# Channel attention with a gated FFN on 8 cores: the Exp issued one thunk later, and two weight buffers in place of three

### Which function is being tuned?

```python
xn = layernorm(x)                                   # x: 4 x 4096 x 2048
# attention among the 32 channels of 64 of each token
qkv = einsum('nlck,cki->nlci', xn.reshape(N, L, 32, 64), Wqkv) + bqkv
q, k, v = split(qkv, 3, axis=-1)
scores = einsum('nlcd,nled->nldce', q, k) / 8
ctx = einsum('nldcm,nlcd->nldm', softmax(scores), v).transpose(0, 1, 3, 2)
s = (einsum('nlck,ko->nlco', ctx, Wout) + bout).reshape(N, L, 2048)
# gated FFN, 2048 -> 8192 -> 2048, int8 weights with a scale per output
fuse = silu((xn @ w_gate) * s_gate) * ((xn @ w_up) * s_up)
g = silu((fuse @ w_down) * s_down)
return x + s * g
```

### What does the change do?

The Exp of a pair leaves `att_pair_fm(ti, i)`, which issues the product, and goes to the beginning of `att_pair_tree(ti, i)`, which sums the result. In the list of thunks `att_pair_fm(ti, i + 1)` stands between the two, and at the head of a block `att_proj(ti - 1)` does as well; `micro` steps are put in after any thunk. The third buffer of gate and up weights goes; the load of the next weight block is emitted one weight block ahead instead of two.

```diff
-        wgu3 = sb("wgu3", [128, 4096], BF16)
-        wgubf_v = [abf[:, 0:4096], abf[:, 4096:8192], wgu3[:, :]]
+        wgubf_v = [abf[:, i * 4096:(i + 1) * 4096] for i in range(2)]
...
-        sl_wgubf = [Slot(), Slot(), Slot()]
+        sl_wgubf = [Slot(), Slot()]
...
             sl_zt1.read(tE)
+            sl_E[sl0].wrote(tE)
+            sl_E[sl0 + 1].wrote(tE)
+            pair_st[(ti, i)] = (tE, ev2, sl0)
+
+        def att_pair_tree(ti, i):
+            tE, ev2, sl0 = pair_st.pop((ti, i))
             tX = P.op("scalar", lambda e, ev=ev2: e.activation(ev, ev, AF.Exp), deps=[tE])
             sl_E[sl0].wrote(tX)
             sl_E[sl0 + 1].wrote(tX)
-            pair_st[(ti, i)] = [tX, tX]
-
-        def att_pair_tree(ti, i):
-            exp_toks = pair_st.pop((ti, i))
+            exp_toks = [tX, tX]
...
         def ffnA_load(m, extra_dep):
-            slot = m % 3
+            slot = m % 2
...
             if loads:
                 micro.append(loads[0])
-                if len(loads) > 1:
-                    micro.append(loads[1])
             for u in range(len(loads)):
-                if u + 2 < len(loads):
-                    micro.append(loads[u + 2])
+                if u + 1 < len(loads):
+                    micro.append(loads[u + 1])
                 micro.extend(tts[u])
```

More of the change, by code:

```diff
@@ L273, in build_program @@
         dma_x = P.new_sem("d_x")
-        dma_wgu = [P.new_sem(f"d_wgu{i}") for i in range(3)]
+        dma_wgu = [P.new_sem(f"d_wgu{i}") for i in range(2)]
         dma_fst = [P.new_sem(f"d_fst{i}") for i in range(4)]
```

### Where does the old version spend its time?

One profiled execution on the slowest core, in us unless ns is written; L12 is line 12 of the kernel. 1 busy time (PEld: TensorE's weight loads), 2 busy tenths in 40 slices (PEclk: granted clock), 3 DMA queues, 4 the chain that ended last, 5 costly groups with the idle time before them and its releaser, 6 DMA issues.

```text
span 5742.2 us, 40659 instructions; the slowest of 8 cores (5713.4 to 5742.2 us)
## 1 busy us (share of the span) xinstructions
PE 3456.6 (60%) x13325; PEld 1354.2 (24%) x13584; DVE 4282.2 (75%) x7511; ACT 1742.4 (30%) x1537; POOL 204.3 (4%) x388
## 2 busy tenths in 40 slices
PE   3545555465645555555555464546555549898989
PEld 0112212122222222122222122212222114343433
DVE  2369999999999999999999999999999941111111
ACT  2313434333333333333333333333434310000000
POOL 0000000000000000000000000000000001111111
PEclk8777777777768777777777777768677769999999
DMA  3110100000000000000000000000000035656564
GB/s 99 35 39 22 35 22 26 23 26 24 25 28 30 20 30 27 22 26 23 27 30 26 23 26 23 26 26 31 20 29 28 7 118 188 205 185 212 187 211 168
DMA packets 184514, 341.52 MB, mean 59 GB/s; under 512 B 47472, under 2 KB 121328, under 8 KB 176112
## 3 DMA queue, kind: packets, MB, share of 16 engines
q0 software_dynamic: 51200, 218.13, 10.6%
q1 hardware_dynamic: 99312, 112.39, 6.2%
q10 hardware_dynamic: 33792, 8.39, 0.7%
HBM read 179.47 MB, written 58.72 MB: 41 GB/s over the span
## 4 chain that ended last, share of the span: by engine, by line
DVE 72%; PE 18%; issue 4%; DMA 3%; SPq 1%; ACT 1%; DVEq 0%; POOL 0%; POOLq 0%; ACTq 0%
PE pb L677 15%; DVE ctx_s L537 11%; DVE E_s L525 10%; DVE E_s L456 10%; DVE zt L473 6%; DVE Zall L496 4%; DVE zt L476 4%; DVE zt L517 3%; DVE zt L514 3%; DVE abf L618 3%; DVE zt L478 3%; DVE zt L446 2%; DVE zt L443 2%; DVE zt L480 2%; DVE Zall L486 2%
## 5 line engine op out<-in xcount | busy, mean ns | idle before, releaser
L462 ACT ACTIVATE E_s<-E_s 128x4096 bf16<-128x4096 bf16 x256 | 926.0, 3617 | 2443.0 <-DVE E_s L456 2435.9
L590 PE MATMUL pb<-xn,abf 128*128 128x512 bf16 x2632 | 1143.4, 434 | 693.7 <-ACT abf L607 687.1
L594 PE MATMUL pb<-xn,abf 128*128 128x512 bf16 x2752 | 1189.3, 432 | 184.9 <-ACT abf L612 78.1
L677 PE MATMUL pb<-xn,abf 128*128 128x512 bf16 x4014 | 940.7, 385 | 125.4 <-DMA xn<-fuse_d 65.4
L590 PE MATMUL pb<-xn,wgu 128*128 128x512 bf16 x1287 | 562.1, 437 | 360.5 <-ACT abf L607 357.3
L696 DVE SCALAR_TENSOR_TENSOR abf<-abf 128x512 bf16<-128x512 bf16 x64 | 44.3, 692 | 926.5 <-ACT abf L691 926.5
L537 DVE TENSOR_TENSOR ctx_s<-ctx_s,E_s 128x2048 bf16<-128x2048 bf16 x496 | 607.6, 1225 | 17.0
L594 PE MATMUL pb<-xn,wgu 128*128 128x512 bf16 x1344 | 583.9, 434 | 57.0 <-ACT abf L612 39.5
L590 PEld LDWEIGHTS pb<-xn,abf 128*128 128x128 bf16 x2752 | 298.3, 108 | 1267.5 <-ACT abf L607 786.0
L525 DVE TENSOR_TENSOR E_s<-zt,E_s 128x4096 bf16<-128x4096 bf16 x256 | 586.8, 2292 | 8.8
L456 DVE TENSOR_TENSOR E_s<-zt,k_sb 128x4096 bf16<-128x4096 bf16 x256 | 586.7, 2292 | 8.8
(11 more groups left out here) (60 smaller groups left out, 2550.5 us busy)
## 6 DMA issues: line engine op xcount, KB each, us to landing
abf<-wd_pk POOLq DMA_DIRECT2D x256, 512.0 KB, 3.6
abf<-wgu_pk POOLq DMA_DIRECT2D x43, 1024.0 KB, 4.6
fuse_d<-abf SPq DMA_DIRECT2D x256, 128.0 KB, 1.8
xn<-fuse_d SPq DMA_DIRECT2D x16, 2048.0 KB, 22.8
wgu<-wgu_pk POOLq DMA_DIRECT2D x21, 1024.0 KB, 4.5
af<-x_fm SPq DMA_DIRECT2D x4, 4096.0 KB, 17.4
af<-x_fm SPq DMA_DIRECT2D x64, 256.0 KB, 2.8
y_fm<-af POOLq DMA_DIRECT2D x64, 256.0 KB, 2.4
```

The lines of the kernel that those rows point to most:

```text
L462: tX = P.op("scalar", lambda e, ev=ev2: e.activation(ev, ev, AF.Exp), deps=[tE])
L590: mmg = P.op("tensor", lambda e, w=w_g, rv=rv, f=(chi == 0), l=(chi == CH - 1), b=gbank: e.matmul(pb[b][:, 0:TT], w, rv, start=f, stop=l), ...
L594: mmu = P.op("tensor", lambda e, w=w_u, rv=rv, f=(chi == 0), l=(chi == CH - 1), b=ubank: e.matmul(pb[b][:, 0:TT], w, rv, start=f, stop=l), ...
L677: mmt = P.op("tensor", lambda e, w=w, rv=rv, f=(m == 0), l=(m == M - 1), b=bank: e.matmul(pb[b][:, 0:TT], w, rv, start=f, stop=l), deps=de ...
```

### How fast was the old version?

| what | value |
|---|---|
| time, median of 3 runs (lowest to highest) | 5892.5 us (5816.05 to 5912.98) |
| the profiled execution, its own time | 5743.76 us |
| its span on the slowest core | 5742.2 us |
| VectorE busy (share of the span) | 4282.2 us (75%) |
| TensorE matmul busy | 3456.6 us (60%) |
| ScalarE busy | 1742.4 us (30%) |
| mean granted TensorE clock of that core | 0.785 |
| Exp, ScalarE, 128x4096, x256 | 926.0 us, 3617 ns each |
| gate and up weight load, 1024 KB, x43 and x21 | 4.6 and 4.5 us from issue to landing |

### What did the forecast say?

The prediction took VectorE to bound the attention stage and added a 19.7 us stall in 15 of 16 blocks, 295 us, to 5892.5 us: about 6,185 us, between 6,050 and 6,350, slower with chance 0.86.

### Did it help?

Run time went up by 3.6%.

The changed kernel took 1.0355 times the time of the kernel before, 95% interval 1.0219 to 1.0491. Its lowest execution took 5916.63 us, the lowest of before in the same series 5734.82 us: 181.8 us more, or 12.1 us for each of the 15 blocks that have a projection at their head.

A forecast was written before the change was run, and what follows sets the result against it.

The forecast's parts named there:

- Nothing to win: Attention stage, 700 to 4500 us: VectorE waited only 3.4 us in all, never for the Exp, so moving it gains next to nothing.
- Harmless in mid-block: Middle of a token block: the later Exp does no harm, as its product is finished a whole pair earlier and evictions are ready.
- The place of the stall: Start of a token block: the Exp of pair 0 falls behind four projection evictions and the following FFN unit's last eviction.
- Nothing gives it back: The 295 us of stalls on VectorE, the engine that sets the end, are not recovered anywhere.
- The two weight buffers: Losing the third weight buffer costs little: a load lands in 4.6 us; one more FFN unit stands before the projection.
- 19.7 us a block, 295 us in all: Block head: VectorE wants the Exp of pair 0 at 2520.49 us, it ends at 2540.2 us; in 15 of 16 blocks.
- The guess that the stall may grow to some 30 us: Block head: one load fewer puts one more FFN unit before the projection, which may lengthen the stall to some 30 us.

### Why was the prediction right, and where its sum was too large?

**The main cause.** VectorE sets the pace of the attention stage, and after the change it stood still at the head of 15 of the 16 token blocks, since ScalarE, which takes its work in order, could not reach the Exp that VectorE needed next: 11 to 19 us a block, 205 to 231 us in all on the cores of one execution, where the kernel before had no such wait. The Exp now stood behind the projection (four evictions on ScalarE, each of which waits for the store of the one before) and behind the three evictions of the FFN unit (32 matmuls) that follows it. With the Exps of the first two pairs of each block put back behind their products, and all else left as changed, the wait was 8 us and the time 1.0005 of the kernel before (0.9936 to 1.0074). That shows the cause: two Exps in each block, out of 16, carry the whole loss.

**Nothing to win.** It was said that VectorE hardly waits in the attention stage, and never for the Exp, so that the move of the Exp could not make it faster. Right: VectorE was busy 4282.2 us before and 4283.2 us after, and the kernel with 14 of 16 Exps late and no stall at the head only comes back to the time before.

**Harmless in mid-block.** Right, for the reason given: the product is done a whole pair earlier. With 14 of 16 Exps late, VectorE's waits for the Exp were 8 us in the whole run.

**The place of the stall.** It was expected at the start of each block with a projection, with the Exp behind the projection's four evictions and one FFN unit. Right: VectorE waited for the Exp of the first pair in each of these 15 blocks. With that Exp put between projection and unit, the wait was still 125.5 us and the time 112.7 us over the kernel before, against 181.8 us for the change as made. So the unit counts, and what stands before it counts too. The traces give the parts. In a second run of the changed kernel the mean wait of 14.1 us a block was 4.1 us for the projection, 6.3 us for the unit and 3.6 us for the Exp itself.

**Nothing gives it back.** Right, where it can be seen: with the Exp of the first pair alone put back, VectorE waited some 146 us in the 15 blocks, and the kernel took 146.3 us more than before.

**The two weight buffers.** They were said to cost little, by one FFN unit more before the projection. Alone they changed the lowest time by 6.2 us (5745.52 against 5739.33 us), and TensorE never waited for a gate or up weight load in the attention stage, nor did it in the changed kernel. But together with the moved Exp the unit counts: with the Exp moved and three buffers kept, the loss was 128.6 us, with both parts 181.8 us. The load that left the head of the block lets one unit's evictions come ahead of the projection, and in both kernels the projection's first eviction runs right behind the unit ahead of it (0.09 us later in the blocks looked at). So it comes later: on the mean of all blocks and cores it began 10.3 us before VectorE was ready for the sum with the move alone, 5.0 us in the changed kernel. With the Exp early that is free, with the Exp late it lengthens the stall.

**The term that was too large: 19.7 us a block, 295 us in all.** The sum took the end of the later unit's evictions, 2536.5 us, from the trace of the kernel before and set the moved Exp behind it. But in that trace the projection itself stood behind the Exp: 6.21 us of waiting for the product and 3.62 us of Exp. Take the Exp out of its place, and the projection and the unit move forward too. With the move alone, the projection's first eviction began 10.8 us before VectorE was ready for the sum; before, it was 0.95 us. The stall in that block was 8.58 us, not 19.7. In the changed kernel, where another unit is ahead, the loss was 181.8 us, 12.1 us a block; 1.0355 of the earlier median of 5892.5 us is 209 us more, inside the forecast range (6,102 us, in 6,050 to 6,350), with 295 us forecast. The guess that the stall may grow to some 30 us had the right direction and not the size.

**Luck in the number.** Two errors of the sum offset each other in part. The 295 us priced the move of the Exp alone, which measured 128.6 us, a ratio of 1.022 by the lowest times; on 5892.5 us that is 6,025 us, below the forecast range. The one unit more, which the sum put at nothing, added the 53 us that brought the result into it. The place and the direction were reasoned; that the time fell into the range was in part luck.

**What the sum left out.** It counted one pair per block as late. When the Exp of the first pair alone was put back, the kernel was still 1.0285 of the kernel before: VectorE then waited 153 us, nearly all of it for the Exp of the second pair, which stood behind the evictions of two FFN units. The units' matmuls begin only after the projection, so the Exps of the first two pairs are both at risk, and the later one stays hidden as long as the first one stalls.

**What stays open.** How much of the projection's share is due to its single staging buffer (2.0 us of waiting before each of three evictions) was not tried; nor whether another place of the units would do as well as the early Exps. The number of buffers and the order of the loads were changed together only, so that the order, and not the missing buffer, lengthens the stall rests on the traces.

### What carries over to other kernels?

An operation that feeds the engine that sets the pace belongs in its engine's queue right behind the operation that makes its input, ahead of all work that waits for other engines or for stores; a late place is free only as long as all that stands before it is ready. Once it is not, the operation's own time is lost as well, here 3.6 us of Exp in each stall. Where an order is changed, look at the places at which the usual lead is gone, here the block's head, and move everything that stood behind the removed operation forward as well, before the new end is added up. And when one wait is taken away, look for the next one behind it: here half the cure (one Exp) gave back a fifth of the loss (146.3 of 181.8 us stayed), the whole one (two Exps) all of it.

### What did the runs show of the hardware?

The unit behind the projection is slower than its number of matmuls says. Busy time of the engines in three stretches of the kernel before, around the block head at 2,520 us (stretch and its length; PE, PEld, DVE, ACT and POOL busy us with their numbers of instructions; granted TensorE clock; DMA share; GB/s):

```profile
2507.00:2520.00 13.00, 0.13 (x3) 0.00 (x0) 11.98 (x28) 5.36 (x4) 0.00 (x0) 0.60 0.06 20
...
2525.00:2530.00 5.00, 4.78 (x11) 1.76 (x13) 4.72 (x7) 1.37 (x2) 0.00 (x0) 0.50 0.25 52
2530.40:2543.00 12.60, 12.30 (x55) 5.12 (x55) 11.20 (x23) 10.03 (x7) 0.00 (x0) 1.00 0.08 21
```

In the kernel before, TensorE had next to nothing to do for 13 us while it waited for the projection's turn. The unit then began at a granted clock of 0.50, the 1.2 GHz level, with matmuls 0.43 us apart for 5 us, and went on at 1.00, the 2.4 GHz level, 0.22 us apart. There VectorE hardly waited for it, 0.60 us.

In the changed kernel it does. The same columns around a block head of that kernel's second run (core 4), where VectorE waited 14.05 us for the Exp behind this unit:

```profile
2590.00:2602.60 12.60, 12.10 (x59) 5.19 (x57) 11.51 (x28) 3.17 (x5) 0.00 (x0) 1.00 0.07 22
2603.10:2608.90 5.80, 1.76 (x16) 1.04 (x16) 5.59 (x7) 2.97 (x5) 0.00 (x0) 0.82 0.11 23
2609.00:2613.60 4.60, 4.60 (x11) 1.61 (x12) 0.86 (x2) 1.29 (x2) 0.00 (x0) 0.50 0.37 86
2614.30:2620.00 5.70, 5.58 (x26) 2.31 (x25) 0.00 (x0) 1.70 (x3) 0.00 (x0) 1.00 0.11 23
```

TensorE worked at 1.00 up to the projection, was busy 1.76 of the 5.80 us of the projection, whose matmuls wait for its evictions, and began the unit at 0.50: 11 matmuls in 4.6 us, 0.43 us apart, then 0.22 us apart again. At the higher level these 11 would have taken some 2.3 us less, an estimate from the two distances. So the gaps in the projection are paid for once more in the unit behind it, just where ScalarE has the Exp queued; this was not foreseen.
